# A gated-linear-attention and mixture-of-experts block: the batch turn rebuilt and unrolled

## The chip, the cores and the metric

The kernel runs on one core of one Trainium2 chip. The metric is the device time of one execution in microseconds (us). Of the core's engines this case uses five: TensorE (PE, with its weight loads shown apart as PEld), VectorE (DVE), ScalarE (ACT), GpSimd (POOL) and SyncE (SP), which here only issues DMAs.

## The reference

Eight batches of 512 tokens with 128 features go through a modulated attention layer and a modulated mixture of eight experts, of which two serve a token.

```python
h = layernorm(x) * (1 + ca) + sa
q, k, v = h @ Wq * 32**-0.5, h @ Wk, h @ Wv          # 4 heads: 32 features of q and k, 64 of v
g = log_sigmoid(h @ gk_w1 @ gk_w2 + gk_b) / 16
S = exp(g_t)[:, None] * S + k_t[:, None] * v_t[None, :]   # scan over the 512 tokens of a batch
o_t = q_t @ S
o = o * rsqrt(mean(o * o) + eps) * rms_w              # per head
x = x + ga * ((o * silu(h @ Wg)) @ Wo)
h = layernorm(x) * (1 + cb) + sb
w = softmax(h @ router_w.T), the two largest of eight, the others 0
x = x + gb * sum_e w_e * (gelu(h @ w1_e.T) @ w2_e.T)
```

ca, sa, ga, cb, sb and gb are rows of `silu(c) @ wmod`, one for each batch; ga and gb are kept at least 0.25 away from zero.

## The kernel before

All of it is written as one program for each engine, with semaphores between them; no scheduler moves anything. It has four stages.

**Setup.** Weights and inputs are loaded, the modulation is computed, and the first-layer expert weights are split in a high and a low part on DVE (`low_parts`).

**Turns.** Each engine has a written order of steps (`pipeline`), and one pass through it is a turn. A step's suffix says for which batch it works: in turn t, `+1` is batch t+1, `+0` batch t and `-1` batch t-1. So a batch is worked on in three turns: norm, projections, gates and decays (p1), attention scores, state and output (p2), second norm, routing and the scatter of rows to the experts (p3). Turns 2 to 5 run in a loop with two turns as its body, the others are written out.

A batch's 512 tokens are four chunks of 128, and a chunk is four sub-blocks of 32. `sums` (L729) gives the running sum of the log gates in each chunk; it multiplies by a `Restart` mask that is zero at each chunk's start. The scores of a sub-block are taken against decays relative to its own middle: for each of the four sub-blocks `differences` (L738) subtracts on DVE, ACT exponentiates (L536) and `keys` (L759) multiplies by K, over 32, 64, 96 and 128 columns of each chunk. Queries have their own exponentials (L541, L547), and the keys at a chunk's end theirs (L747, L764). Q, K and the rank-16 gate product UT are copied out of PSUM by ACT first (L498, L510, L492).

The two largest logits are found on DVE by comparing all 64 pairs (L862 to L881). The gate row ga of a batch is spread over the partitions by a small matmul each turn (L1162) and multiplied into Wo (L831).

**Blocks.** Rows are sorted by expert in DRAM. 39 blocks of 256 rows go through the expert layers; the first 16 need only batches 0 to 5 (`EARLY`). The last steps of batches 6 and 7 are written between the early blocks, in the string called the drain: a number there is an expert block, `fill` the first transposes and products. ACT changes its function table between exponentials, SiLU and GELU.

**Tail.** The two expert results of each token are loaded, added, multiplied by gb, added to X and stored.

## Time and profile before

| what | value |
|---|---|
| time, median of 3 executions | 478.79 us |
| the three executions | 471.23, 478.79, 478.82 us |
| span of the profiled execution | 466.7 us |
| time of the profiled execution | not given apart; the span is 4.5 us under the lowest of the three times and 12.1 us under the median |
| PE, PEld, DVE busy | 370.3, 306.3, 294.7 us |
| ACT, POOL busy | 263.2, 162.7 us |
| mean granted PE clock | 0.90 of full |

The span runs from the first to the last instruction of one profiled execution; what a time has beyond it lies before and after the program. Busy times are unions of an engine's instructions, so an engine that waits a little in each of many places shows a low share without a large gap anywhere.

### The profile page before, as it was taken

The numbers are of one execution on the slowest core, as the hardware profiler recorded it, in microseconds if no ns is written. First come the engines' busy times: TensorE is split into PE (matmuls) and PEld (weight loads), VectorE is DVE, ScalarE is ACT, GpSimd is POOL, SyncE is SP. The second block draws the span as 40 slices with busy tenths as digits, with TensorE's granted clock in tenths as the row PEclk, the third lists the DMA queues.
The fourth block names the chain that finished last, engine by engine and source line by source line (L and its number), as shares of the span: only waits on it lengthen the run. The fifth ranks groups of instructions, "written<-read, shape, count | busy, mean of one in ns | idle before, by whom it ended". The sixth has DMA issues, their size and how long they took to land. (4 is left out here: it accounts for less than half of the span.)

```text
span 466.7 us, 8503 instructions
## 1 busy us (share of the span) xinstructions
PE 370.3 (79%) x2362; PEld 306.3 (66%) x2363; DVE 294.7 (63%) x839; ACT 263.2 (56%) x570; POOL 162.7 (35%) x215
## 2 busy tenths in 40 slices
PE   3939689699699689689689675988998999999600
PEld 2226476387386466556556665978898999999600
DVE  4684676796796787787786787265553344334067
ACT  3583665845846836836926814575755656566200
POOL 4000000033033041051060060257688888876600
PEclk9988979979779799799799796999999999999855
DMA  7930000000000000000010012122254222221087
GB/s 230 279 123 2 0 0 1 1 15 32 1 24 24 2 29 17 0 33 13 0 34 14 1 41 63 48 59 80 65 151 121 81 81 79 72 71 36 9 318 222
DMA packets 27523, 28.80 MB, mean 62 GB/s; under 512 B 4414, under 2 KB 22225, under 8 KB 27361
## 3 DMA queue, kind: packets, MB, share of 16 engines
q1 hardware_dynamic: 22944, 19.92, 14.2%
q0 software_dynamic: 4544, 8.47, 5.5%
q8 instruction: 16, 0.26, 0.2%
q14 instruction: 19, 0.15, 0.1%
HBM read 16.62 MB, written 12.67 MB: 63 GB/s over the span
## 5 line engine op out<-in xcount | busy, mean ns | idle before, releaser
L418 POOL TENSOR_TENSOR PadP<-Id 128x1 f32<-128x1 f32 x47 | 11.0, 235 | 219.3 <-DVE SlotI L929 192.0
L1267 PE MATMUL ps<-W,G 128*128 x624 | 75.9, 275 | 0.0
L1267 PEld LDWEIGHTS ps<-W,G 128*128 128x128 f32 x624 | 73.1, 192 | 0.0
L430 POOL DMA_INDIRECT expert_rows<-HR,SlotI x64 | 63.8, 997 | 21.6 <-issue 21.2
L441 POOL DMA_INDIRECT expert_out<-YS,Ids x62 | 64.8, 1045 | 18.6 <-issue 16.4
L601 ACT ACTIVATE G<-ps 128x512 f32<-128x512 f32 x78 | 46.4, 599 | 10.4 <-PE ps L1255 5.1
L1253 PE MATMUL ps<-XThi,W1b 128*128 128x256 f32 x156 | 48.1, 309 | 3.3 <-DVE XTlo L1015 3.0
L1009 DVE CAST W1b<-W 128x1024 fp32r x39 | 27.7, 710 | 36.4 <-PE ps L1255 30.5
L1255 PE MATMUL ps<-XThi,W1b 128*128 128x256 f32 x156 | 44.7, 287 | 0.0
L1254 PE MATMUL ps<-XTlo,W1b 128*128 128x256 f32 x156 | 44.7, 287 | 0.0
L618 ACT ACTIVATE YS<-ps,Ids 128x128 f32<-128x128 f32 x62 | 19.5, 366 | 34.6 <-PE ps L1267 34.6
L773 DVE TENSOR_TENSOR PT<-ps,Causal 128x512 f32<-128x512 f32 x32 | 21.8, 682 | 25.4 <-PE ps L1128 25.4
L1128 PE MATMUL ps<-QB,KT 128*128 128x128 f32 x256 | 34.6, 292 | 1.1 <-ACT QB L554 1.1
L1144 PEld LDWEIGHTS ps<-VG,PT 128*128 128x128 f32 x256 | 33.1, 191 | 3.2 <-issue 1.8
L1113 PE MATMUL ps<-Wvg,HT 128*128 128x512 f32 x64 | 33.2, 644 | 1.6 <-ACT Sg L527 1.6
L1128 PEld LDWEIGHTS ps<-QB,KT 128*128 128x128 f32 x256 | 32.7, 207 | 2.0 <-ACT QB L554 1.5
L1178 PE MATMUL ps<-Id,O 128*128 128x128 f32 x64 | 13.9, 390 | 25.0 <-DVE O L823 25.0
L1253 PEld LDWEIGHTS ps<-XThi,W1b 128*128 128x128 f32 x156 | 30.5, 195 | 4.3 <-DVE XTlo L1015 4.3
L1144 PE MATMUL ps<-VG,PT 128*128 128x64 f32 x256 | 32.5, 270 | 0.3 <-DVE PT L773 0.3
L1187 PE MATMUL ps<-WoB,OT 128*128 128x128 f32 x128 | 27.5, 402 | 5.2 <-ACT OT L575 2.7
L1187 PEld LDWEIGHTS ps<-WoB,OT 128*128 128x128 f32 x128 | 25.7, 308 | 7.8 <-ACT OT L575 4.3
L1254 PEld LDWEIGHTS ps<-XTlo,W1b 128*128 128x128 f32 x156 | 30.5, 196 | 0.0
(206 smaller groups left out, 762.4 us busy)
## 6 DMA issues: line engine op xcount, KB each, us to landing
XR<-expert_rows SPq DMA_DIRECT2D x39, 130.0 KB
Y<-expert_out SPq DMA_DIRECT2D x8, 512.0 KB, 7.2
W<-in_w1T SPq DMA_DIRECT2D x1, 2048.0 KB, 10.6
W<-in_w2T SPq DMA_DIRECT2D x1, 2048.0 KB, 7.8
out<-X SPq DMA_DIRECT2D x8, 256.0 KB, 3.7
expert_rows<-PadRow SPq DMA_DIRECT2D x9, 130.0 KB, 2.8
expert_rows<-HR,SlotI POOLq DMA_INDIRECT x64, 2.3
expert_out<-YS,Ids POOLq DMA_INDIRECT x62, 2.3
```

The lines of the kernel that those rows point to most:

```text
L430: nc.gpsimd.indirect_dma_start(rows_dram, bass.IndirectOffsetOnAxis(ap=SlotI[u][:, k, c:c + 1], axis=0), HR[u][:, k, c, :], None, bounds_c ...
L441: nc.gpsimd.indirect_dma_start(y_dram, bass.IndirectOffsetOnAxis(ap=Ids[to][:, half, 0:1], axis=0), YS[to][:, half, :], None, bounds_check ...
L601: nc.scalar.activation(G[r % 2][:, k, :], bank_h(j, r)[n][:].rearrange("p (k t) -> p k t", k=KB), ACT.Gelu).then_inc(s["gelu"], 1)
L1009: v.tensor_copy(W1b[r % 2][:], W1[:, bass.ds(at, 1), :, :].rearrange("p o a n -> p (o a) n")).then_inc(s["w1_b"], 1)
L1113: mm((pjA, pjB)[c % 2][:], HT[:, c * P:(c + 1) * P], Wvg[:], start=True, stop=True).then_inc(s["vg_ps"], 1)
L1128: ins = mm(ps[:, :, i, :], KT[:, c, i, :], QB[:, :, t0:t0 + SUB], start=True, stop=True)
L1144: ins = mm(o[:, h * HV:(h + 1) * HV], PT[c % 2][:, h, :], VG[:, c, h * HV:(h + 1) * HV], start=(c == 0), stop=(c == 0 or h == H - 1), skip ...
L1187: ins = mm(psO[:, c * P:(c + 1) * P], OT[:, j, c * P:(c + 1) * P], WoB[:, j, :], start=(j == 0), stop=(j == 1))
L1253: mm(o, w1[0], XThi[r % 2][:], start=True, stop=False)
L1254: mm(o, w1[0], XTlo[r % 2][:], start=False, stop=False)
L1255: ins = mm(o, w1[1], XThi[r % 2][:], start=False, stop=True)
L1267: ins = mm(bank_y(j, r)[:, half * D:(half + 1) * D], G[r % 2][:, k, t], w2, start=(k == 0), stop=(k == KH - 1))
```

## The change

The turn is written anew on all engines, and nothing in the expert layers or the tail's arithmetic is touched. What it does:

- `gk_w1 @ gk_w2` is multiplied once at setup (`Wgl`), so the gates are one product of 128 by 512 for each batch; UT and its copy go. K and Q are no longer copied out of PSUM: DVE reads them there, times their decays.
- The running sums are four scans of 128 columns that add both terms of the gate at once (`scan`), without mask and without the addition ahead. They grow upwards now, so the exponentials' signs turn.
- Key decays are factored: one subtraction `Dif` and two exponentials (`EK`, `EQ`) relative to each sub-block's middle, and 64 factors for each partition (`Fx`, `Fe`) that carry a sub-block's keys to a later middle or to the chunk's end.
- ACT applies the first norm, in four instructions (`n1`), with a bias that DVE makes in one small one (`nb`).
- Routing takes DVE's sorted eight maxima and their positions straight from PSUM (`ra`); the softmax runs on the sorted values. The start of each expert's region sits in the count from the beginning.
- The router's weights stand beside the identity (`IdRw`), so one product gives logits and the transposed rows (`lb`); ACT copies these rows in two halves (`be`).
- ga and gb are spread over the partitions once, at setup, for all batches (`gate_rows`, `spread`, 8 products of 256 columns and 4 copies), instead of a matmul each turn and 8 products at the end.
- The low parts of the expert weights are made in turns 0 to 3, not ahead of turn 0, and the expert weights are loaded last.
- PSUM banks are given to steps anew, the orders are new, each engine's steps of batch t+2 (statistics, first norm) join the turn, and all turns are written out, without a loop.
- In the drain the steps of batch 7 stand up to three blocks earlier, and its scatter follows block 4, not block 5.

```diff
-    with eng.Fori(0, pairs) as i:
-        for j in range(2):
-            turn(i * 2 + (first + j), (first + j) % 2)
+    for t in range(-max(k for n, k in steps), B - min(k for n, k in steps)):
+        for name, k in steps:
+            if 0 <= t + k < B:
...
-            v.tensor_scalar(out[:, c, :], src[:, c, :], MV[:, k, c, 0:1], Rstd[:, k, c:c + 1],
-                            ALU.subtract, ALU.mult).then_inc(s[done], 1)
-        nc.scalar.copy(K[:], pjB[:].rearrange("p (c t) -> p c t", c=C)).then_inc(s["k_sb"], 1)
-        nc.scalar.copy(UT, pjA[0:LR, :]).then_inc(s["uT"], 1)
+        v.scalar_tensor_tensor(Nmr[:], MV[:, 0, :, 0], -1.0, Rstd[:, 0, :], ALU.mult, ALU.mult).then_inc(s["nmr"], 1)
+        for c in range(C):
+            ins = nc.scalar.activation(Xh[:, c, :], X[:, b, c, :], ACT.Identity, scale=Rstd[:, 0, c:c + 1], bias=Nmr[:, c:c + 1])
...
-        v.tensor_tensor(GL[:], GL[:], Ln1[:], ALU.add).then_inc(s["g16"], 1)
-        v.tensor_tensor_scan(Cum[:].rearrange("p c i s -> p (c i s)"), Restart[:].rearrange("p c t -> p (c t)"),
-                             GL[:], 0.0, ALU.mult, ALU.subtract).then_inc(s["cum"], 1)
+        for c in range(C):
+            t = slice(c * P, (c + 1) * P)
+            v.tensor_tensor_scan(Cum[:, c, :, :].rearrange("p i s -> p (i s)"), Ln1[:, t], Rl[:, t], 0.0,
+                                 ALU.add, ALU.add).then_inc(s["cum"], 1)
+        if 0 < b <= 4:
+            low(b - 1)
...
-        for i in range(NS):
-            ref = Cum[:, :, i, SUB // 2 - 1:SUB // 2].to_broadcast([P, C, SUB * (i + 1)])
-            v.tensor_tensor(KT[:, :, i, 0:SUB * (i + 1)], ref,
-                            Cum[:, :, 0:i + 1, :].rearrange("p c i s -> p c (i s)"), ALU.subtract).then_inc(s["difk"], 1)
-        v.tensor_tensor(ExpQ[:, 0, :].rearrange("p (c i s) -> p (c i) s", c=C, i=NS), Cum[:].rearrange("p c i s -> p (c i) s"),
-                        Cum[:, :, :, SUB // 2 - 1:SUB // 2].rearrange("p c i s -> p (c i) s").to_broadcast([P, C * NS, SUB]),
-                        ALU.subtract).then_inc(s["difq"], 1)
-        v.tensor_tensor(ExpQ[:, 1, :].rearrange("p (c t) -> p c t", c=C),
-                        Cum[:, :, NS - 1, SUB - 1:SUB].to_broadcast([P, C, P]),
-                        Cum[:].rearrange("p c i s -> p c (i s)"), ALU.subtract).then_inc(s["difq"], 1)
+        v.tensor_tensor(Dif[:].rearrange("p (n s) -> p n s", s=SUB), Cum[:].rearrange("p c i s -> p (c i) s"),
+                        ref.rearrange("p c i o -> p (c i) o").to_broadcast([P, C * NS, SUB]), ALU.subtract).then_inc(s["dif"], 1)
+        v.tensor_tensor(Fx[:, :, 0:3, :], src.rearrange("p c (o i) -> p c o i", o=1).to_broadcast([P, C, 3, NS]),
+                        ref[:, :, 1:NS, :].to_broadcast([P, C, 3, NS]), ALU.subtract).then_inc(s["fd"], 1)
+        v.tensor_tensor(Fx[:, :, 3, :], src, Cum[:, :, NS - 1, SUB - 1:SUB].to_broadcast([P, C, NS]), ALU.subtract).then_inc(s["fd"], 1)
...
-            k = KT[:, :, i, 0:SUB * (i + 1)]
-            nc.scalar.activation(k, k, ACT.Exp, scale=1.0 / GATE_NORM).then_inc(s["expk"], 1)
-            nc.scalar.activation(ExpQ[:, k, :], ExpQ[:, k, :], ACT.Exp, scale=1.0 / GATE_NORM).then_inc(s["expq"], 1)
-        nc.scalar.activation(ExpB[:], Cum[:], ACT.Exp, scale=1.0 / GATE_NORM).then_inc(s["expb"], 1)
+        nc.scalar.activation(EK[:], Dif[:], ACT.Exp, scale=1.0 / GATE_NORM).then_inc(s["expk"], 1)
+        nc.scalar.activation(EQ[:], Dif[:], ACT.Exp, scale=-1.0 / GATE_NORM).then_inc(s["expq"], 1)
+        table(LOG)
+        nc.scalar.activation(Fe[:], Fx[:], ACT.Exp, scale=1.0 / GATE_NORM).then_inc(s["fx"], 1)
+        nc.scalar.activation(Fst[:], Cum[:, :, :, SUB // 2 - 1], ACT.Exp, scale=-1.0 / GATE_NORM).then_inc(s["fx"], 1)
...
-        for i in refs:
-            k = KT[:, :, i, 0:SUB * (i + 1)]
-            v.tensor_tensor(k, k, K[:, :, 0:SUB * (i + 1)], ALU.mult).then_inc(s["ktil"], 1)
-        v.tensor_tensor(KE[:], K[:], ExpQ[:, 1, :].rearrange("p (c t) -> p c t", c=C), ALU.mult).then_inc(s["ktil"], 1)
+        v.tensor_tensor(kdiag, bK[:].rearrange("p (c i s) -> p c i s", c=C, i=NS),
+                        EK[:].rearrange("p (c i s) -> p c i s", c=C, i=NS), ALU.mult).then_inc(s["khat"], 1)
+        for i in range(1, NS):
+            v.tensor_tensor(KT[:, :, i * P:i * P + i * SUB].rearrange("p c (j s) -> p c j s", s=SUB), kdiag[:, :, 0:i, :],
+                            Fe[:, :, i - 1, 0:i].rearrange("p c (j o) -> p c j o", o=1).to_broadcast([P, C, i, SUB]),
+                            ALU.mult).then_inc(s["koff"], 1)
+        v.tensor_tensor(KE[:], kdiag[:, 0:C - 1], Fe[:, 0:C - 1, NS - 1, :].rearrange("p c (j o) -> p c j o", o=1).to_broadcast([P, C - 1, NS, SUB]),
+                        ALU.mult).then_inc(s["ke"], 1)
...
-        v.tensor_tensor(QE[:], Q[:], ExpQ[:, 0, :], ALU.mult).then_inc(s["qe"], 1)
-        v.tensor_tensor(QS[:], Q[:], ExpB[:], ALU.mult).then_inc(s["qs"], 1)
+        v.scalar_tensor_tensor(QE[:], bQ[:], float(HK ** -0.5), EQ[:], ALU.mult, ALU.mult).then_inc(s["qe"], 1)
+        v.tensor_tensor(QS[:], QE[:, P:].rearrange("p (c i s) -> p c i s", c=C - 1, i=NS),
+                        Fst[:, 1:, :].rearrange("p c (i o) -> p c i o", o=1).to_broadcast([P, C - 1, NS, SUB]),
+                        ALU.mult).then_inc(s["qs"], 1)
...
-        v.tensor_tensor(Rk[:, 0, :, :, :], other, mine, ALU.is_gt).then_inc(s["rk01"], 1)
-        v.tensor_tensor(Rk[:, 1, :, :, :], other, mine, ALU.is_equal).then_inc(s["rk01"], 1)
-        v.tensor_tensor(rk[1], rk[1], bf, ALU.mult).then_inc(s["route"], 1)
-        v.tensor_tensor(rk[0], rk[0], rk[1], ALU.add).then_inc(s["route"], 1)
-        v.tensor_reduce(Sm[:, 2, :, :].rearrange("p c e -> p (c e)"), Rk[:, 0, :, :, :].rearrange("p c e j -> p (c e) j"),
-                        axis=AX.X, op=ALU.add).then_inc(s["rk4"], 1)
+        for c in range(C):
+            wait(dve, "row_h", 2 * b + c // 2 + 1)
+            v.max(Top[:, c, :], lg[c]).then_inc(s["top"], 1)
+        for c in range(C):
+            wait(dve, "top", C * b + c + 1)
+            v.max_index(At[:, c, :], Top[:, c, :], lg[c]).then_inc(s["at"], 1)
+        wait(dve, "at", C * b + C)
+        v.tensor_tensor(Sel2[:], At[:, :, 0:TOP].rearrange("p c (k o) -> p k c o", o=1).to_broadcast([P, TOP, C, E]),
+                        IotaE[:].rearrange("p (o q e) -> p o q e", o=1, q=1).to_broadcast([P, TOP, C, E]),
+                        ALU.is_equal).then_inc(s["sel2"], 1)
...
-        h2 = bank_back(b)[:].rearrange("p (o c d) -> p o c d", o=1, c=C).to_broadcast([P, TOP, C, D])
-        nc.scalar.copy(HR[u][:, :, :, 0:D], h2).then_inc(s["row_h"], 1)
+        nc.scalar.copy(HR[u][:, :, 2 * j:2 * j + 2, 0:D], h2).then_inc(s["row_h"], 1)
...
-        v.tensor_copy(PickB[:], Id[0:B, bass.ds(b, 1)].to_broadcast([B, P])).then_inc(s["silu_b"], 1)
-        mm(psT[:, 0:D], PickB[:], RowsAll[:, 0, :], start=True, stop=True).then_inc(s["rows_ps"], 1)
+        for b in range(B):
+            ins = mm(bGate[b // 2][:, b % 2 * 2 * D:(b % 2 + 1) * 2 * D], PickAll[:, b, :], Wmod[0:B, 0:2 * D], start=True, stop=True)
+            v.tensor_copy(Gate[:, :, 2 * i:2 * i + 2, :],
+                          bGate[i][:].rearrange("p (b j d) -> p j b d", b=2, j=2)).then_inc(s["gate"], 1)
...
-            ins = mm(psT[:, c * E:(c + 1) * E], H2T[:, c * P:(c + 1) * P], Rw[:], start=True, stop=True)
-            ins = nc.tensor.transpose(bank_back(b)[:, c * P:(c + 1) * P], H2T[:, c * P:(c + 1) * P], Id[:])
+            ins = mm(bLg[j][:, c * LW:(c + 1) * LW], H2T[:, t:t + P], IdRw[:], start=True, stop=True)
...
-        "p1_stats+1 p2_mask0+0 p2_wob+0 p1_norm+1 p2_mask1+0 p2_state+0 p2_out01+0 p3_norm-1 "
+        "qe:0 qs:0 st1:2 kt:0 x2:-1 st2:-1 mk0:0 sta:0 mk1:0 n2:-1 stb:0 wob:0 mk2:0 nb:2 scan:1 fd:1 "
```

On DVE, in a turn of the middle, the decays of keys and queries. Before (KT holds the keys of the four sub-blocks, ExpQ the exponentials of the queries and of the chunk's end):

```order
L744 TENSOR_TENSOR ExpQ<-Cum 128x512
L747 TENSOR_TENSOR ExpQ<-Cum 128x512
L853 COPY LG<-ps 128x32
L823 TENSOR_TENSOR O<-O,Ms 128x1024
L223 REGISTER_ALU
L759 TENSOR_TENSOR KT<-KT,K 128x4x32
L223 REGISTER_ALU
L759 TENSOR_TENSOR KT<-KT,K 128x4x64
```

Now, at the seam of two turns (`khat` is L785, `on` L861):

```order
L785 TENSOR_TENSOR KT<-ps,EK 128x16x32
L861 TENSOR_TENSOR O<-O,Ms 128x1024
L800 TENSOR_TENSOR KE<-KT,Fe 128x384
L808 SCALAR_TENSOR_TENSOR QE<-ps,EQ 128x512
L814 TENSOR_TENSOR QS<-QE,Fst 128x384
L792 TENSOR_TENSOR KT<-KT,Fe 128x4x32
L792 TENSOR_TENSOR KT<-KT,Fe 128x4x64
L792 TENSOR_TENSOR KT<-KT,Fe 128x4x96
L873 TENSOR_TENSOR X<-ps,X 128x512
```

The output's normalisation stands behind one key product of the next batch, which reads PSUM, and ahead of all its other work.

On DVE, the routing of batch t-1. Before:

```order
L862 TENSOR_TENSOR Xh<-LG 128x256
L863 TENSOR_TENSOR Xh<-LG 128x256
L864 TENSOR_REDUCE R<-LG 128x4
L868 TENSOR_TENSOR Xh<-Xh,Before 128x256
L223 ISA
L870 TENSOR_TENSOR Sm<-LG,R 128x32
L223 REGISTER_ALU
L873 TENSOR_TENSOR Xh<-Xh 128x256
L223 REGISTER_ALU
L875 TENSOR_REDUCE Sm<-Xh 128x32
L879 TENSOR_SCALAR Sel<-Sm 128x4x8
L881 TENSOR_SCALAR Sel<-Sm 128x32 x2
```

Now:

```order
L852 TENSOR_TENSOR O<-ps,Sg 128x512
L880 MAX Top<-ps 128x8 x4
L883 MAX_INDEX At<-Top,ps 128x8 x4
L885 TENSOR_TENSOR Sel<-At,IotaE 128x64
L888 COPY Sel<-Count 128x8
L890 TENSOR_TENSOR Sel<-Sel 128x4x8
L894 SCALAR_TENSOR_TENSOR Count<-FromCarry,Sel 128x40
L768 TENSOR_TENSOR Dif<-Cum 128x512
```

Five 256-column instructions and the small ones around them give way to eight on eight columns; the routing moved behind the first half of the output gate.

On PE, the output's transposes and projection (`to0`, `to1`, `pr`). Before:

```order
L1213 MATMUL ps<-Id,H2T 128x128 x4
L1178 MATMUL ps<-Id,O 128x128 x8
L223 REGISTER_ALU
L1187 MATMUL ps<-WoB,OT 128x128 x8
L223 ISA
L223 REGISTER_ALU
L1152 MATMUL ps<-Id,KE 128x128 x3
```

Now:

```order
L1101 MATMUL ps<-HT,Wk 128x512
L1119 MATMUL ps<-Wvg,HT 128x512
L1092 MATMUL ps<-HT,Wq 128x512
L1119 MATMUL ps<-Wvg,HT 128x512
L1196 MATMUL ps<-IdRw,O 128x128 x4
L1127 MATMUL ps<-IdRw,KE 128x128 x3
L1196 MATMUL ps<-IdRw,O 128x128 x4
L1119 MATMUL ps<-Wvg,HT 128x512
L1205 MATMUL ps<-WoB,OT 128x128 x8
L1155 MATMUL ps<-VG,KEt 128x256 x2
L1077 MATMUL ps<-IdRw,Xh 128x128 x4
```

The transposes and the projection of batch t-1 moved past the turn's seam, behind and between four 512-column projections of batch t.

## Rows read from the trace of the kernel before

**Rows 1.** The page's first line.

```profile
span 466.7 us, 8503 instructions
```

**Rows 2.** Busy time by stage: window, length, five engines (instructions), PE clock, DMA.

```profile
0.00:22.56 22.56, 14.36 (x28) 5.79 (x29) 10.96 (x33) 8.97 (x21) 5.79 (x26) 1.00 0.82 249
22.56:49.39 26.83, 19.43 (x89) 13.19 (x89) 18.22 (x42) 16.34 (x34) 0.44 (x1) 0.87 0.16 67
49.39:81.02 31.63, 25.34 (x131) 18.20 (x131) 21.86 (x59) 20.43 (x42) 0.00 (x0) 0.89 0.00 1
...
148.19:182.10 33.91, 27.46 (x148) 20.11 (x146) 26.15 (x80) 21.67 (x45) 8.03 (x9) 0.90 0.05 16
...
215.87:249.75 33.88, 27.58 (x148) 20.44 (x147) 26.23 (x80) 21.66 (x45) 8.03 (x9) 0.90 0.05 16
249.75:289.25 39.50, 27.43 (x162) 22.86 (x162) 31.48 (x96) 20.14 (x44) 8.08 (x9) 0.84 0.10 28
289.25:353.69 64.44, 58.47 (x483) 57.26 (x483) 33.77 (x118) 38.79 (x85) 38.54 (x47) 0.97 0.29 80
353.69:437.94 84.25, 84.25 (x735) 84.13 (x736) 31.76 (x69) 49.70 (x120) 65.42 (x85) 1.00 0.26 72
437.94:466.73 28.79, 1.92 (x16) 1.73 (x16) 15.92 (x24) 0.60 (x2) 3.82 (x5) 0.54 0.63 219
```

**Rows 3.** Waits in the turn 148.19 to 182.10: total us, times, longest.

```profile
PE ps L1178 <- DVE O L823: 3.5, 1, 3.5
...
DVE PT L773 <- PE ps L1128: 3.2, 2, 3.0
DVE O L823 <- ACT Ms L571: 2.8, 1, 2.8
...
DVE O L813 <- ACT OT L564: 0.8, 1, 0.8
```

**Rows 4.** DVE by shape: count | busy us, mean ns | idle before.

```profile
L729 DVE TENSOR_TENSOR_SCAN Cum<-Restart,GL 128x512 f32<-128x512 bf16 x8 | 10.1, 1261 | 0.3
...
L759 DVE TENSOR_TENSOR KT<-KT,K 128x512 f32<-128x512 f32 x8 | 5.5, 683 | 0.0
...
L686 DVE TENSOR_SCALAR Xh<-X,MV,Rstd 128x128 f32 x16 | 4.6, 374 | 0.0
...
L759 DVE TENSOR_TENSOR KT<-KT,K 128x384 f32<-128x384 f32 x8 | 4.4, 551 | 0.0
...
L862 DVE TENSOR_TENSOR Xh<-LG 128x256 f32<-128x256 f32 x8 | 3.3, 418 | 0.1
...
L759 DVE TENSOR_TENSOR KT<-KT,K 128x128 f32<-128x128 f32 x8 | 2.3, 284 | 0.0
L891 DVE TENSOR_TENSOR_SCAN Count<-FromCarry,Sel 128x40 f32<-128x40 f32 x8 | 1.9, 242 | 0.3
...
L853 DVE COPY LG<-ps 128x32 f32<-128x32 f32 x8 | 1.5, 182 | 0.0
```

**Rows 5.** PE in the timeline: start us, length us, what.

```profile
158.24 1.97 PE L1178 MATMUL ps<-Id,O 128*128 128x128 f32 x8 [3.51 <-DVE O L823]
...
160.88 3.47 PE L1187 MATMUL ps<-WoB,OT 128*128 128x128 f32 x16 [0.68 <-ACT OT L575]
...
174.32 1.03 PE L1092 MATMUL ps<-HT,W1k 128*16 128x512 f32 x2
...
183.40 1.01 PE L1205 MATMUL ps<-Rw,H2T 128*128 128x8 f32 x8
...
300.83 2.03 PE L1187 MATMUL ps<-WoB,OT 128*128 128x128 f32 x16
```

**Rows 6.** Busy time in a short window.

```profile
158.20:160.85 2.65, 1.97 (x8) 1.57 (x8) 2.65 (x7) 2.33 (x7) 0.00 (x0) 0.50 0.00 0
```

**Rows 7.** ACT by line.

```profile
L618 ACT ACTIVATE YS<-ps,Ids 128x128 f32<-128x128 f32 x62 | 19.5, 366 | 34.6 <-PE ps L1267 34.6
...
L521 ACT ACT_TABLE_LOAD x8 | 10.3, 1283 | 0.1
```

928 lines of the change are left out of this document (488 added, 440 removed), and 6 rows, old and new, of the table min_val.

## The prediction, made before the changed kernel ran

> **What bounds the kernel now.** I first cut the span of 466.7 us [rows 1] into stages by the starts of the eight running sums on DVE, which come once in a turn, and read the windows between them [rows 2]. Ahead of the first lie 22.6 us. The seven distances to the eighth are 26.8, 31.6, 33.2 and four times 33.8 to 33.9, together 227.2 us. Then 39.5 us pass until the first expert block's first product, 64.4 us with 16 early blocks and the last steps of two batches, 84.3 us with 23 late blocks, in which PE is busy all the time at full clock, and 28.8 us of tail. The change is about the turns: 227.2 + 39.5 us, 57% of the span.
>
> A middle turn takes 33.9 us, of which PE is busy 27.5, DVE 26.2 and ACT 21.7 [rows 2]. No engine is full, so the turn is set by engines that wait for one another. DVE waits 6.8 of its missing 7.7 us in four places: 3.2 for scores, 2.8 for the root of the output norm, which on ACT stands behind the change back from the SiLU table (1.28 us) [rows 7], and 0.8 for a square; PE waits 3.5 for the normalised output that comes out of this [rows 3]. PE then pays a second time: right after that wait its clock is granted at half, 0.50 (1.2 GHz) in the window from 158.20 [rows 6], and the eight transposes and sixteen projection instructions take 1.97 and 3.47 us; at full clock the sixteen take 2.03 [rows 5]. Taking the transposes at half of theirs, the dip costs 1.0 + 1.4, with the small ones beside them about 2.6 us. So PE has 24.9 us of work at full clock in a turn.
>
> **The change part by part, for one middle turn.**
>
> DVE, removed: the gate addition, two query-and-end subtractions, KE and QS, five instructions of 0.68 us (3.4); the 512-column sum 1.26; the key differences and products, four of each at 0.28, 0.42, 0.55 and 0.68 (3.9); the first norm's four of 0.37 (1.5); five comparisons and sums over 256 columns at 0.42 (2.1); some eight small ones of 0.18 to 0.22 (1.7) [rows 4]. Together 13.9 us in 32 instructions. Added: `Dif` and the key product from PSUM 1.4, three factor products of 0.28, 0.42 and 0.55 (1.25), KE and QS on 384 columns 1.1, four sums of 128 columns, and small ones: two for the factors 0.4, `Nmr` 0.2, three in the routing 0.6, eight maxima and positions. Two prices aren't in the trace. A sum of 128 columns: by the line through 40 columns (0.24) and 512 (1.26) it is 0.43, so four are 1.7; bounds are 1.26, if only columns counted, and 2.0. A maximum or position over eight logits: the nearest row is the copy of 32 from PSUM, 0.18 [rows 4]; eight are 1.4, between 0.8 and 2.5, since a position may take two passes. Sum 8.1 us in 25 instructions. Neighbours on DVE overlap by some 0.08 us, so seven fewer instructions give 0.5 less: net -5.3, and DVE goes from 26.2 to 20.9 us. Turns 0 to 3 carry in addition the low parts of the expert weights, 1.9 us each, which stood ahead of turn 0 and between its steps.
>
> ACT, removed: copies of UT, Q and K, 1.8; four key exponentials, 1.8; the exponential of the sum, 0.6; the row copy of 1.0. Added: two half copies, 1.2; two more small exponentials, 0.4; four of the first norm at 0.37 [rows 7], 1.5. Net -2.1: 21.7 to 19.6 us. Two table loads stay, but the load back now stands behind the root of the output norm, which comes at the turn's start, and ahead of the second norm's.
>
> PE, removed: the rank-16 product 0.9 (two instructions of 512 columns end 1.03 after their start [rows 5]), the gate row 0.3, logits 1.0 [rows 5], rows back 0.6. Added: the fused logits and rows, eight instructions of 136 columns, 1.05. Net -1.8: 24.9 to 23.1 us at full clock.
>
> Now the order. A wait at the head of a queue holds all behind it, so I walked one turn with these durations and 0.1 to 0.2 us for each hop between engines. Time 0 is DVE's key product of batch t. Output norm of t-1 until 1.9, KE 2.4, queries 3.1, QS, statistics of t+2 and factor products to 5.7. On PE the transposes of t-1, waiting for the norm while three projections run ahead of them, end at 3.2; ACT copies until 3.6, then KEt and the four head copies of the queries until 6.6, which PE's first scores need; the projection of t-1 runs meanwhile (3.7 to 5.6), so DVE finds it ready for x2. DVE waits about 0.4 for the first scores, 0.6 for the second norm's root behind the table load, and 1.0 for the square of the first output half, which on ACT stands behind the row copies. The 3.2 and the 2.8 us of before have no such place: the sums of squares are followed on DVE by routing and the next keys, under which ACT takes the root. That gives 20.9 + 2.0 us plus some 1.5 for chained small instructions, about 24.4 us. PE, 23.1 of it at full clock, is nearly as full. It still waits for the norm's result, now some 1.5 us, and I expect that the clock dips in some turns or for part of a dip: a dip that covers work as before costs 2.6. I take half of it and call the turn **26 us**.
>
> The rest: the three first distances shrink in the same ratio (26/33.9 = 0.77) to 20.6, 24.3 and 25.5; four times 26 is 104. The low parts, partly in DVE's waits, cost 3.5. Together 177.9 instead of 227.2: **-49.3 us**. After the eighth sum DVE has no next batch, so it saves the share of its work that is gone but has the table of blocks between; by the ratio 30.4, by my walk 36; I take 34: **-5.5**. Ahead of the first sum a serial chain through rank-16 product and low parts goes, and 8 spreading products of 256 columns with 4 copies come; I take **-0.5**, bounds -3 and +4. Early blocks: rows back and small steps, **-1.5**; the late blocks are PE's and stay. The late blocks' first load waits for eight padding writes in SP's queue, in the same distance from block 12 as before, so routing batch 7 sooner brings nothing. Tail: 0; the 8 products that go there lay under the last scatters. Sum -56.8, so 409.9 of span, and on the median 478.8 - 56.8 = **422 us**. Had the profiled execution been like the lowest one, with 4.5 us around the span, it would be 414; the range covers it.
>
> One rule is weighed against a row. The turns 2 to 5 are a loop, the one after it is written out; both take 33.8 to 33.9 us [rows 2], so the trace shows no price of the branch and I give unrolling nothing, either way. The Trainium skill, "Runtime: NRT & Kernel Launch", section Instruction fetch mechanics, says that a taken branch to a target outside the fetched pages stalls the engine, and that kernels therefore prefer full unrolling; by it each pass of the loop would win something here, and the sum would be lower by that.
>
> **The rivals.**
>
> *The clock never falls* (0.24). If PE's gaps are short enough, every turn takes the 24.4 us of the walk: 1.6 less in seven turns, 11 us: 411. For it: PE at 23.1 of 24.4 us would be as full as in the early blocks, where the clock is 0.97 [rows 2]. Against: the norm still comes late to PE.
>
> *The dip stays and hits full work* (0.20). PE has 23.1 us of work, and a dip of the same length over busy stretches costs up to 3.4; with 1.5 of waits the turn is 28: 422 + 7 x 2 = 436. For it: every middle turn of before has one [rows 2, 6]. The Trainium skill, "TensorE: Matmul & The Clock Gate", section HAM oscillation, describes this: a loop that leaves PE waiting in each pass is throttled in each pass. By that rule this rival would be the forecast; the trace before agrees with it, a dip in each turn behind the 3.5 us wait.
>
> *The turn becomes one closed chain* (0.04; slower). Keys from PSUM, output norm, transposes, copy, projection, x2, statistics, root behind a table load, second norm, transposes, copy, logits, row copy, routing, positions, next keys: 16 hops on three engines, each step of batch t-1 between steps of t, closed once a turn. Their own durations make about 19.3 us. Each hop lies behind other work in a fixed order. If a hop waits 1.1 us on average, the turn is 37: seven turns 22 us longer than before, 500 us. It decides from some 0.9 us a hop. For it: before, one such wait of 2.8 us drew one of 3.5 after it. Against: every engine has some 5 us less to queue.
>
> *The work removed was cover* (0.04; same). The turn stays near 33 because waits grow where instructions went: 473. Against: three of four DVE waits of before stand right behind steps that moved.
>
> **How the numbers follow.** Forecast 0.48 at 422; the rivals 0.24, 0.20, 0.04, 0.04. A kernel of this kind can be told from no change at about 2%, 9.6 us. The turn's bounds from the unknown prices are -1 and +1.6 us, so the forecast's own range is 412 to 435. The range reaches the neighbours on both sides: **404 to 444**. Faster by over 2%: 0.92, with 0.04 each for the other two.
>
> **What would show it.** Distances of the first of four sums 25 to 27 us in the middle turns; DVE busy 21 of them, PE 23 to 26, ACT 19 to 20; no DVE wait over 1.5 us; the maxima at 0.1 to 0.25 us; late blocks at 84 us and a tail at 28 to 29 as before. Wrong would be: a PE clock of 0.5 in long stretches, a wait of several us for the normalised output, or the first sum later than 26 us.

## The result, and the profile after

The changed kernel takes 396.86 us (median of 5 runs, 395.89 to 398.77) where the kernel before took 472.81 (median of 5, 471.23 to 478.82). The ratio is 0.843, 95% interval 0.839 to 0.848; two executions of the kernel before, 478.79 and 478.82, belong to a slower state of the chip and stay out of it. The sign was forecast, the size was not: 422 us was said, with a range that began at 404. The profiled execution has a span of 396.9 us and a time of 398.77.

The page of the changed kernel, its first line and the busy times (share of the span, instructions):

```profile
span 396.9 us, 8434 instructions
PE 332.8 (84%) x2300; PEld 286.6 (72%) x2301; DVE 252.2 (64%) x812; ACT 246.6 (62%) x563; POOL 170.3 (43%) x212
```

Its stages, cut as in [rows 2]: at the starts of the running sums (now the first of four scans), at the first expert product, the first late block and the last product. Window, length, five engines (instructions), PE clock, DMA share, GB/s:

```profile
0.00:22.79 22.79, 14.48 (x37) 9.53 (x39) 8.71 (x40) 10.29 (x28) 5.57 (x23) 1.00 0.86 264
22.79:39.36 16.57, 15.47 (x70) 9.95 (x68) 11.09 (x34) 12.95 (x27) 0.00 (x0) 1.00 0.20 82
39.36:62.11 22.75, 21.49 (x125) 16.02 (x124) 19.65 (x57) 17.38 (x39) 0.00 (x0) 0.92 0.01 1
109.05:132.52 23.47, 21.86 (x139) 16.89 (x139) 22.15 (x81) 19.53 (x45) 9.18 (x9) 1.00 0.07 24
132.52:156.33 23.81, 21.94 (x142) 17.32 (x142) 20.49 (x79) 19.77 (x46) 9.17 (x9) 1.00 0.08 24
179.37:217.97 38.60, 28.51 (x183) 23.59 (x182) 28.91 (x111) 19.24 (x45) 10.36 (x11) 0.92 0.10 28
217.97:283.98 66.01, 60.04 (x475) 59.05 (x476) 30.61 (x108) 38.87 (x84) 42.81 (x51) 0.92 0.29 83
283.98:368.10 84.12, 84.12 (x736) 83.94 (x734) 30.99 (x68) 50.13 (x121) 61.97 (x80) 1.00 0.24 68
368.10:396.90 28.80, 0.01 (x1) 0.00 (x0) 15.97 (x24) 0.62 (x2) 3.88 (x5) 0.57 0.63 219
```

Two things are to be seen. All of the gain lies between the first and the eighth running sum: 156.6 us where it was 227.2 [rows 2]. A middle turn takes 23.5 us, PE is busy 21.9 of them, and its granted clock is 1.00, the full 2.4 GHz. Everything behind the eighth sum gained nothing: 38.6 and 66.0 us are together 104.6, and were 103.9 before.

The waits of PE and DVE in the middle turn 109.05 to 132.52 (total us, times, longest):

```profile
PE ps L1196 <- DVE O L861: 1.1, 1, 1.1
DVE X L873 <- PE ps L1205: 0.6, 1, 0.6
PE ps L1236 <- DVE Count L894: 0.4, 1, 0.4
DVE PT L824 <- PE ps L1146: 0.2, 1, 0.2
```

Of DVE's 6.8 us in four waits [rows 3] 0.8 are left in this turn, and PE's wait for the normalised output is 1.1 where it was 3.5. This turn also carries a low part of the expert weights on DVE. In the next one, 132.52 to 156.33, which carries none, DVE waits 1.6 us more, for the first output square (ACT's Sq).

The new instructions, by shape (count | busy us, mean ns):

```profile
L757 DVE TENSOR_TENSOR_SCAN Cum<-Ln,Rl 128x128 f32<-128x128 f32 x32 | 10.9, 403 | 0.0
L880 DVE MAX8 Top<-ps 128x8 f32<-128x8 f32 x32 | 3.2, 159 | 6.6 <-ACT HR L605 6.6
L883 DVE FIND_INDEX8 At<-Top,ps 128x8 uint32<-128x8 f32 x32 | 4.7, 166 | 0.0
L883 DVE MATCH_VALUE_LOAD At<-Top,ps 128x8 f32 x32 | 2.3, 73 | 0.0
L494 ACT ACTIVATE Xh<-X,Nmr,Rstd 128x128 f32<-128x128 f32 x32 | 13.1, 484 | 0.0
```

### The profile page after: what moved, and what is told of

Its sections match the earlier page's. It is cut to its first block, busy times and chain, and to the rows that moved or that the text cites. A ratio compares the mean times of both kernels' runs of the same rounds, so it can differ in the third digit from the quotient of the medians.

```text
span 396.9 us, 8434 instructions
## 1 busy us (share of the span) xinstructions
PE 332.8 (84%) x2300; PEld 286.6 (72%) x2301; DVE 252.2 (64%) x812; ACT 246.6 (62%) x563; POOL 170.3 (43%) x212
## 3 DMA queue, kind: packets, MB, share of 16 engines
q1 hardware_dynamic: 22832, 19.92, 16.6%
## 4 chain that ended last, share of the span: by engine, by line
PE 61%; DVE 22%; issue 8%; ACT 4%; DMA 2%; DVEq 1%; POOL 1%; SPq 0%; POOLq 0%; ACTq 0%
PE ps L1279 17%; PE ps L1146 5%; PE ps L1265 5%; PE ps L1267 4%; PE ps L1266 4%; PE ps L1205 4%; PE ps L1119 4%; PE ps L1181 2%; PE ps L1196 2%; DVE PT L824 2%; DVE Ms L856 2%; DVE O L861 2%; PE ps L1069 2%; PE ps L1248 2%; PE ps L1155 2%
## 5 line engine op out<-in xcount | busy, mean ns | idle before, releaser
L420 POOL DMA_INDIRECT expert_rows<-HR,SlotI x64 | 72.2, 1128 | 21.2 <-issue 21.2
L1279 PE MATMUL ps<-W,G 128*128 x624 | 78.8, 281 | 0.0
L1279 PEld LDWEIGHTS ps<-W,G 128*128 128x128 f32 x624 | 76.0, 198 | 0.0
L408 POOL TENSOR_TENSOR PadP<-IdRw 128x1 f32<-128x1 f32 x47 | 10.8, 230 | 144.6 <-DVE HR L908 128.4
L1000 DVE CAST W1b<-W 128x1024 fp32r x39 | 27.4, 702 | 38.0 <-PE ps L1267 33.6
L1265 PEld LDWEIGHTS ps<-XThi,W1b 128*128 128x128 f32 x156 | 30.2, 194 | 9.6 <-issue 5.7
L1181 PEld LDWEIGHTS ps<-VG,PT 128*128 128x128 f32 x256 | 32.3, 193 | 6.6 <-issue 3.3
L1119 PE MATMUL ps<-Wvg,HT 128*128 128x512 f32 x64 | 36.1, 647 | 0.7 <-issue 0.7
L1267 PEld LDWEIGHTS ps<-XThi,W1b 128*128 128x128 f32 x156 | 30.2, 194 | 0.0
L1006 DVE TENSOR_TENSOR XTlo<-ps,XThi 128x256 fp32r<-128x256 f32 x39 | 16.5, 424 | 16.7 <-ACT XThi L630 16.7
L824 DVE TENSOR_TENSOR PT<-ps,Causal 128x512 f32<-128x512 f32 x32 | 21.9, 684 | 5.9 <-PE ps L1146 5.9
```

The costliest lines, as they stand in the source:

```text
L420: nc.gpsimd.indirect_dma_start(rows_dram, bass.IndirectOffsetOnAxis(ap=SlotI[u][:, k, c:c + 1], axis=0), HR[u][:, k, c, :], None, bounds_c ...
L824: v.tensor_tensor(PT[c % 2][:], bSc[c][:].rearrange("p (h t) -> p h t", h=H), cm, ALU.mult).then_inc(s["pt"], 1)
L1119: mm(bV[c][:], HT[:, c * P:(c + 1) * P], Wvg[:], start=True, stop=True).then_inc(s["vg_ps"], 1)
L1181: ins = mm(o, PT[c % 2][:, h, :], VG[:, c, h * HV:(h + 1) * HV], start=(c == 0), stop=(c == 0 or h == H - 1), skip_group_check=True)
L1265: mm(o, w1[0], XThi[r % 2][:], start=True, stop=False)
L1267: ins = mm(o, w1[1], XThi[r % 2][:], start=False, stop=True)
```

## The experiments

Sixteen kernels ran. Times are medians; the ratio is to the kernel before, run in the same group on the same chip (its medians there: 470.0 to 471.0). The changed kernel's ratio is 0.843. "Turn" is the distance of two running sums in the middle of the profiled run. Where two values stand, the first is of turns that hold a low part and the second of the next turn, which holds none; the changed kernel has 23.5 and 23.8.

The changed kernel was not run again in these groups, so a difference to it compares two ratios, and some intervals overlap with its 0.839 to 0.848. What a step is worth is therefore read from the distances in the profiles. The two first distances are the least steady: 39.3 us together in the changed kernel, and 36.9 to 39.2 in four kernels whose edits act later in the turn or behind the eighth sum (softmax's end, root, table, drain).

| kernel | time, us | ratio (95%) | turn, us |
|---|---|---|---|
| before, PE filled | 472.0 | 1.004 (0.998 to 1.009) | 34.0 |
| before, unrolled | 470.6 | 1.003 (1.000 to 1.007) | 33.6 to 33.7 |
| late norm | 425.0 | 0.903 (0.895 to 0.912) | 27.9 |
| late norm, filled | 415.4 | 0.883 (0.875 to 0.892) | 26.3 |
| extra PE product | 401.3 | 0.855 (0.851 to 0.859) | 24.2, 24.5 |
| extra DVE copy | 399.9 | 0.850 (0.846 to 0.854) | 23.8 to 24.2, 23.5 |
| low parts in front | 401.7 | 0.853 (0.851 to 0.856) | 23.5, 23.8 |
| first norm on DVE | 401.1 | 0.851 (0.847 to 0.855) | 24.4, 23.5 |
| table later | 392.6 | 0.836 (0.832 to 0.840) | 23.5 |
| gates by DMA | 390.7 | 0.831 (0.827 to 0.836) | 23.5 |
| softmax's end later | 393.6 | 0.838 (0.833 to 0.843) | 23.0 |
| root of batch 7 later | 394.2 | 0.837 (0.833 to 0.842) | 23.5 |
| drain as before | 392.7 | 0.833 (0.830 to 0.836) | 23.5 |
| the four together | 379.5 | 0.806 (0.804 to 0.809) | 23.0 |
| with the exponential later | 378.4 | 0.805 (0.803 to 0.808) | 23.0 |
| with the positions later | 378.6 | 0.805 (0.803 to 0.808) | 23.0 |

### Does the half clock cost what I gave it?

Before, PE filled:

```diff
+                wait(pe, "pt", C * b + C)
+                if not last(b):
+                    for n in range(3):
+                        mm(psS0[:], Id[:], Wvg[:], start=True, stop=True)
                 wait(pe, "onrm", b + 1)
```

> The kernel before, with three products of 512 columns (about 1 us each at full clock) put on PE just ahead of its wait for the normalised output (3.5 us in each middle turn). They write into the bank that the transposes then overwrite, and nothing reads them. Theory A (the half clock follows from that wait, and costs about 2.5 us a turn on the path): the eight transposes take 1.0 to 1.2 us where they took 1.97, the sixteen projection instructions 2.0 where they took 3.5, the middle turn goes from 33.9 to about 31.4, and the time falls by 15 to 18 us. Theory B (the clock falls for another reason, or the dip lies beside DVE's work and is off the path): the turn stays at 33.9, the time within 3 us.

Four rows of PE's timeline in the turn 182.06 to 216.06, whose clock is 0.95 in the mean (0.90 before):

```profile
192.10 1.09 PE L1181 MATMUL ps<-Id,O 128*128 128x128 f32 x8 [0.93 <-DVE O L823]
194.20 2.05 PE L1190 MATMUL ps<-WoB,OT 128*128 128x128 f32 x16 [1.01 <-ACT OT L575]
...
202.18 0.45 PE L1162 MATMUL ps<-Wmod,PickB 8*128 8x128 f32 x2 [1.87 <-DVE PickB L779]
202.56 2.93 PE L1170 MATMUL ps<-VG,KEt 128*128 128x256 f32 x6
```

A "dip" is here a stretch in which PE's granted clock falls to half. The dip behind the wait is gone, as said: transposes 1.09 us for 1.97, projection 2.05 for 3.47 [rows 5]. The turn is still 34.0 us. What PE won, it waited for again. The gate row's product needs a small copy from DVE (PickB), and PE comes to it at the same place in the turn with or without the dip, 20.1 us after the running sum filled and 20.3 in the kernel before:

```profile
168.44 0.46 PE L1162 MATMUL ps<-Wmod,PickB 8*128 8x128 f32 x2 [1.53 <-issue]
168.82 1.56 PE L1170 MATMUL ps<-VG,KEt 128*128 128x256 f32 x6
```

(These two are of the kernel before, turn 148.19 to 182.10; there DVE's copy ended at 168.34, just ahead of the product.) DVE adds the projection to X 16.1 us into the turn filled and 16.2 before, so the slow projection came just in time. Filled, a shorter dip fell later in the turn, 2.93 us for six instructions that take 1.56 before, and within 6 us PE had made that up. So in the kernel before the dip lay beside DVE's work. My sentence "PE then pays a second time" read a true row wrongly: the clock fell, and nobody waited for it. Theory B.

In the changed kernel the same question, with the normalisation moved to a late place in the order of DVE:

```diff
-                "qe:0 qs:0 st1:2 kt:0 x2:-1 ...
+                "qe:0 qs:0 st1:2 on:-1 kt:0 x2:-1 ...
-                "... khat:1 on:0 ke:1"
+                "... khat:1 ke:1"
```

> The changed kernel, with DVE's output normalisation moved back in its order, behind the end keys, both query products and the statistics of the next batch (0.55, 0.69, 0.56 and about 1.3 us). PE's wait for it should grow from 1.15 to about 4.2 us in each middle turn. Theory A (a long wait there is what makes the clock fall, and the changed kernel escaped that): the wait of 4.2 us comes back with a half clock behind it, the projection's sixteen instructions take 3.5 us, and the turn grows from 23.5 to about 29 (3.1 of wait and 2.5 of dip): the time 35 to 40 us over that of the changed kernel, some 435. Theory B (no dip comes back, since the rest of the turn keeps PE busy): only the wait is paid, the turn is 26.6, the time some 418.

One turn as a window, and PE's timeline in it:

```profile
120.48:148.40 27.92, 23.34 (x139) 18.30 (x139) 22.25 (x81) 19.69 (x45) 9.07 (x9) 0.94 0.06 20
```

```profile
135.24 1.08 PE L1196 MATMUL ps<-IdRw,O 128*128 128x128 f32 x4 [4.11 <-DVE O L861]
136.76 1.06 PE L1196 MATMUL ps<-IdRw,O 128*128 128x128 f32 x4
137.62 1.54 PE L1119 MATMUL ps<-Wvg,HT 128*128 128x512 f32 x2
138.99 1.95 PE L1205 MATMUL ps<-WoB,OT 128*128 128x128 f32 x16
```

And with the wait filled (three products ahead of `wait(pe, "onrm", b + 1)`, as above, into the transposes' bank):

> The same late normalisation, with three products of 512 columns on PE inside the wait, which nothing reads. Theory A (the wait's length makes the dip): no half clock behind it, the turn about 26.6 us, and the time 15 to 18 us under that of the late normalisation alone. Theory B: no difference between the two.

The same two views of it:

```profile
115.29:141.63 26.34, 24.44 (x145) 18.05 (x145) 22.25 (x81) 19.54 (x45) 9.10 (x9) 1.00 0.07 22
```

```profile
125.78 2.74 PE L1192 MATMUL ps<-Wvg,IdRw 128*128 128x512 f32 x6
129.96 0.66 PE L1199 MATMUL ps<-IdRw,O 128*128 128x128 f32 x4 [1.45 <-DVE O L861]
```

With a wait of 4.1 us the dip comes back in every turn: four transposes take 1.08 us where they take 0.66 filled. Filled, the clock is 1.00 and the turn 26.3. So an unfilled wait brings the dip (theory A in its mechanism), and it costs 1.6 us here, not the 2.5 expected: it is over when the projection begins (1.95 us at full clock). The 3.0 us of wait cost 2.9. The times moved less than expected too: 425.0 us for some 435, and 9.6 us won by filling for 15 to 18. Behind the changed kernel's own wait of 1.1 us no dip follows. Between 1.1 and 4.1 us these runs give no fixed rule: below, one wait of 2.6 us is followed by a dip in one kernel and by none in another.

### Does the loop cost anything?

```diff
-            with eng.Fori(0, pairs) as i:
-                for j in range(2):
-                    turn(i * 2 + (first + j), (first + j) % 2)
-            for t in range(first + 2 * pairs, B - 1):
+            for t in range(first, B - 1):
```

> The kernel before, with the loop over turns 2 to 5 written out and nothing else changed. Theory A (the loop's branch costs nothing here, since the looped and the written-out turn both took 33.8 to 33.9 us): middle turns 33.9, time within 2 us. Theory B (a part of the changed kernel's gain beyond the forecast comes from having no loop): the turns fall by up to 1 to 2 us each, the time by 4 to 8.

Nothing that the time shows; the turns are 0.0 to 0.3 us shorter. Theory A.

### What sets the changed turn?

Extra PE product and extra DVE copy:

```diff
+                if c == 3 and b > 0:
+                    mm(bV[c][:], HT[:, c * P:(c + 1) * P], Wvg[:], start=True, stop=True)
```

> The changed kernel with one more product of 512 columns on PE (1.0 us at full clock, its result is overwritten by the same product again) ahead of the last value product of batches 1 to 7. Theory A (the turn is now set by PE's own work, 21.9 us, and its one wait of 1.15 us for the normalised output): the middle turn grows by about 1.0 us, from 23.5 to 24.5, the time by 6 to 7 us. Theory B (it is set by DVE, busy 22.2 of 23.5 us): the turn grows by 0.3 us or less, the time by 0 to 2 us. Theory C (a closed chain through both): something between, and both extra pieces cost.

```diff
+                if b < B - 1:
+                    wait(dve, "dum", b)
+                    v.tensor_copy(Dum[:], X[:, b, :, :].rearrange("p c d -> p (c d)")).then_inc(s["dum"], 1)
```

> The changed kernel with one more instruction of 512 columns on DVE in each turn (a copy into a tile that nothing reads, about 0.37 to 0.7 us) ahead of the output weights' product. Theory A (PE sets the turn): the middle turn stays at 23.5 us, the time within 1 us. Theory B (DVE sets it): the turn grows by the whole duration of the copy, the time by 3 to 5 us. Theory C: the turns with the low parts grow, those without stay.

The product added 0.7 us to every middle turn, by which PE's busy time grew too (22.6 for 21.9): theory A, though 1.0 was expected. The copy (0.42 us) added 0.3 to 0.7 in turns with a low part, and nothing where there is none (23.46, where the changed kernel has 23.81): theory C. The low parts in front:

```diff
-                if 0 < b <= 4:
-                    low(b - 1)
+                if b == 0:
+                    for n in range(4):
+                        low(n)
```

> The changed kernel with the four low parts of the expert weights (1.9 us each on DVE) all behind the first running sum of batch 0, ahead of its other steps, and none in turns 0 to 3. The forecast priced the low parts in the turns at 3.5 us together. Theory A (PE sets the turn and the low parts cost nothing there): the distances of the running sums in the middle stay at 23.5 us, the first distance grows by about 7 us, and the time rises by 6 to 8. Theory B (DVE sets the turns): each of turns 1 to 3 falls by up to 1.9 us, to 21.6, and the time changes by 2 us or less.

Its windows from the first to the fourth sum, and one of DVE's waits in the middle turn 89.81 to 113.29:

```profile
22.76:46.47 23.71, 17.95 (x70) 11.54 (x68) 18.20 (x43) 13.15 (x27) 0.00 (x0) 0.86 0.13 51
46.47:66.35 19.88, 19.68 (x125) 15.38 (x124) 17.93 (x55) 17.46 (x39) 0.00 (x0) 1.00 0.00 1
66.35:89.81 23.46, 21.59 (x139) 16.96 (x139) 20.48 (x78) 19.44 (x45) 9.01 (x9) 1.00 0.07 24
```

```profile
DVE O L853 <- ACT Sq L579: 1.7, 1, 1.7
```

DVE is busy 1.7 us less in the third distance, which is the same 23.46: the low parts fill a wait of 1.7 us for the first output square. In front they cost 7.1 us of the first distance, of which the second gives 2.9 back (its clock is 1.00, where the changed kernel has 0.92). So the low part in the second distance may cost something there; how much of the 2.9 us is the clock isn't shown. The first norm on DVE (in `nb`'s place four `tensor_scalar`, none on ACT):

> The changed kernel with the first norm back on DVE: four instructions of about 0.28 us each net (0.37 in the profile of the kernel before) in the place where DVE made the bias, and 1.65 us off ACT. Theory A (PE sets the turn): turns and time stay within 1 us. Theory B (DVE sets it): the turns grow by 1.0 to 1.2 us, the time by 7 to 8 us.

A turn with a low part and one without:

```profile
88.49:112.86 24.37, 21.85 (x139) 16.89 (x139) 23.07 (x82) 18.12 (x40) 9.18 (x9) 1.00 0.07 24
137.23:160.69 23.46, 21.59 (x139) 16.97 (x139) 21.44 (x80) 18.12 (x40) 9.17 (x9) 1.00 0.08 25
```

It costs 0.9 us in a turn with a low part and nothing without: neither theory whole. The turn is PE's: 21.9 us of work, 1.1 of wait for the normalisation and 0.4 for the count. DVE is just as full while it carries a low part: 0.4 us more there cost 0.3 to 0.7 and 0.9 cost 0.9, while without a low part neither costs anything.

The softmax's end moved behind the query products takes from that wait:

```diff
-                "qe:0 qs:0 st1:2 kt:0 ... rd:-1 rc:-1 khat:1 on:0 ke:1"
+                "qe:0 qs:0 rc:-2 st1:2 kt:0 ... rd:-1 khat:1 on:0 ke:1"
```

> The changed kernel with the softmax's last three small instructions on DVE (0.5 us) moved from ahead of the next key product and the output's normalisation to behind the query products. PE waited 1.15 us for the normalisation in each middle turn. Theory A (PE's work and this wait set the turn): the wait falls to 0.65, the middle turn from 23.5 to 23.0, the time by 3 to 4 us. Theory B (DVE's chain around the turn sets it, and the order of its pieces does not matter): the turn stays at 23.5.

The wait fell to 0.6 us and the turn by 0.5 to 22.96, as the sum of PE's work (21.9) and its waits (0.6 and 0.4) says. Theory A.

### Where did the gain behind the eighth sum go?

In the changed kernel, PE in the early blocks:

```profile
237.62 0.36 PE L1265 MATMUL ps<-XThi,W1b 128*128 128x256 f32 x1 [2.57 <-ACT G L623]
239.12 3.56 PE L1279 MATMUL ps<-W,G 128*128 x16
...
251.62 0.36 PE L1265 MATMUL ps<-XThi,W1b 128*128 128x256 f32 x1 [2.00 <-ACT G L623]
253.40 3.27 PE L1279 MATMUL ps<-W,G 128*128 x16
```

Twice PE waits for a GELU output. ACT works its steps in their written order, so a step whose input is late holds all behind it: ACT stood idle 3.2 us ahead of a root of batch 7 and 1.7 ahead of an exponential, and loaded two tables each time. Behind either wait of PE sixteen products soon run at half clock (3.56 and 3.27 us, 1.95 at full).

```diff
-                "... wob:7 mk2:7 mk3:7 ...", table ahead of n2:6
+                "... n2:6 stb:7 wob:7 mk2:7 table mk3:7 ..."
```

> The changed kernel with the early blocks' table on DVE (twelve small instructions, 2.95 us) moved from ahead of the second norm of batch 6 to between the third and the fourth masked scores of batch 7, where DVE waited 1.88 and then 2.32 us. PE waited 2.9 us for that norm in the stretch after the eighth running sum, which took 38.6 us against 34 in the forecast. Theory A (the table stands on the path of that stretch): 2 to 3 us come off it, and off the time. Theory B (the stretch is set by ACT or by the scatter of batch 5 and the first block's load): the wait moves to another place, and the time stays within 1 us.

```diff
-                "... ot0:7 ot1:7 1 r2:7 2 3 h2t:7 ..."
+                "... ot0:7 ot1:7 1 2 r2:7 3 h2t:7 ..."
```

> The changed kernel with ACT's root for batch 7's second norm behind block 2's steps, not ahead of them. In the profile ACT stood idle 3.2 us at this step's head, then loaded its table twice, and PE waited 2.6 us for the next GELU output and ran the next sixteen second-layer products at half clock (3.56 us for 1.95). Theory A (the wait at the head of ACT's queue makes the early stage longer than before): the early stage falls by 2 to 4 us, to 62 to 64, and so does the time. Theory B (the two table loads do it, in either place): within 1 us.

The table later took the stretch behind the eighth sum from 38.6 to 34.0 us and the root later took the early blocks from 66.0 to 63.4: theory A both times, with the table worth more than the 2 to 3 us expected. Both put a step where the kernel before has it. But not all of the 2.6 us is the root's. With the table later and the root left in place, the same wait of PE is not followed by a dip, and the early blocks take 64.4 us:

```profile
232.70 0.35 PE L1265 MATMUL ps<-XThi,W1b 128*128 128x256 f32 x1 [2.57 <-ACT G L623]
234.20 1.95 PE L1279 MATMUL ps<-W,G 128*128 x16
```

So some 1.6 us of the 2.6 hang on a dip that comes in one kernel and not in another behind the same wait, and about 1.0 is left for the root itself. The whole drain as before, with these two:

> The changed kernel with the steps between the early blocks where the kernel before has them: the table between the third and fourth masked scores, the root behind block 2, and the second norm's logits, row copies, routing and scatter of batch 7 one to three blocks later than in the changed kernel. Theory A (only the two steps at the head of a queue made the changed kernel's drain slow): as with those two edits alone, 396.9 - 4.3 - 2.7 = 389.9 us. Theory B (the later steps of batch 7 are better in their old places too, since PE has more products between them): below 388. Theory C (the earlier scatter is worth something): above 392.

392.7 us, not 389.9: theory C. The 389.9 is a sum, not a run, so it is better to compare profiles: from the first expert product to the last, this kernel takes 148.9 us, and the combination below, which has both edits and the changed kernel's other places, 146.1. In the changed kernel PE does not wait for the late blocks' first load; here it does. SP's queue in this kernel (start us, length us), the padding writes and the load behind them:

```profile
261.44 8.56 SPq L341 DMA_DIRECT2D expert_rows<-PadRow  x8
274.45 8.93 SPq L324 DMA_DIRECT2D XR<-expert_rows  x6
```

PE's timeline behind it:

```profile
276.60 0.69 PE L1248 MATMUL ps<-IdRw,XR 128*128 128x128 f32 x2 [2.35 <-DMA XR<-expert_rows]
```

The same wait in the kernel before, among PE's waits from 289.25 to 353.69:

```profile
PE ps L1236 <- DMA XR<-expert_rows: 1.6, 1, 1.6
```

So the sooner routing of batch 7 takes this wait away, and in the changed kernel the two steps at a head of a queue cost more than that.

### The gates by DMA, and all together

```diff
+            sp.wait_ge(s["rows_fin"], 1)
+            sp.dma_start(gate_dram.rearrange("b (j d) -> b j d", j=2), RowsAll).then_inc(s["gate_ps"], 16)
+            sp.wait_ge(s["gate_ps"], 16)
+            for j in range(2):
+                sp.dma_start(Gate[:, j, :, :], gate_dram[:, j * D:(j + 1) * D].rearrange("(o b) d -> o b d", o=1).to_broadcast([P, B, D])).then_inc(s["gate"], 16)
             sp.dma_start(W1[:, :, 1, :].bitcast(F32), w1T)
```

(and without `gate_rows`, `spread`, `PickAll` and the waits for them)

> The changed kernel with the gates of all batches spread over the partitions by DMA: the eight rows are written to DRAM and read back by all 128 partitions (1 MB), in place of 8 products of 256 columns, which take 7.2 us on PE ahead of the first value product, and 4 copies of 0.69 us on DVE, the last of which ends just ahead of the first running sum. Theory A (these products delay the first turn): the first running sum starts 4 to 5 us sooner, at about 18 us, and the time falls by as much. Theory B (the gates arrive too late by DMA, or the inputs' loads are delayed): what is won at the start is lost ahead of the first output weights' product, and the time stays within 1 us.

The first sum starts at 17.8 us, 5.0 sooner, and the time fell by about 6. Theory A; the other microsecond lies in the two first distances, which differ as much without this edit.

> The changed kernel with all four edits of the last group together: the table later, the gates by DMA, the softmax's end later, the root of batch 7 behind block 2. Theory A (the four lie in different stretches and add): 396.9 - 4.3 - 6.2 - 3.2 - 2.7 = 380.5 us. Theory B (a part of each was the spread of the first two turns, whose sum was 37.1 to 39.3 us in these runs): 383 to 386.

379.5 for 380.5: the pieces add (theory A). The exponential and the positions, on top of it:

```diff
-                "sex:7 4 5-15"
+                "4 sex:7 5-15"
-                "... 4 rc:7 rd:7 5 table2 ..."
+                "... 4 rd:7 5 rc:7 table2 ..."
```

> The combination, with batch 7's exponential on ACT behind block 4's steps, not ahead of them (ACT stood idle 1.7 us at its head in the changed kernel and PE then waited 2.0 us for GELU), and the softmax's end on DVE behind block 5. Theory A (as with the root: the idle head is the cost): 1.5 to 2.5 us under the combination. Theory B (the scatter of batch 7 comes later and the late blocks' first load with it): the early stage keeps its length or grows.

```diff
-                "k:0 v1:0 q:0 ... p3:0 v0:1 ps:-1"
+                "k:0 ps:-2 v1:0 q:0 ... p3:0 v0:1"
```

> The same with batch t-1's positions on PE behind the next batch's keys, not ahead of them, where PE waited 0.4 us for the count. Theory A (every wait on PE counts): the turn falls by 0.4 us, the time by 2 to 3. Theory B (DVE's slots, which stand ahead of the normalisation, then come later and PE's wait for the normalisation grows by as much): no change.

The exponential gave 1.1 us of the 1.5 to 2.5 expected, and 0.4 of them lie ahead of the first sum (17.3 for 17.7 us), where the edit does nothing; the ranges of the five executions overlap (378.7 to 379.9 and 378.3 to 379.5). The positions gave nothing: PE's wait of 0.7 for the count vanished and its wait for the normalisation became 1.5. That is theory B: with PE at 21.5 us of work in a turn of 23.0, what one wait gives up the other takes. The fastest kernel, by no more than the noise, is the one with the exponential later, 378.4 us, 0.805 of the time before. Its stages:

```profile
0.00:17.31 17.31, 9.23 (x24) 5.39 (x26) 5.44 (x35) 8.78 (x25) 5.57 (x23) 1.00 0.65 181
...
122.74:145.71 22.97, 21.60 (x139) 16.98 (x139) 20.53 (x79) 19.44 (x45) 8.01 (x9) 1.00 0.08 24
168.59:202.18 33.59, 27.59 (x183) 21.95 (x181) 28.66 (x111) 19.22 (x45) 10.50 (x12) 0.95 0.13 36
202.18:263.40 61.22, 58.45 (x475) 57.27 (x476) 30.07 (x108) 39.19 (x84) 42.06 (x50) 0.94 0.33 89
```

## Why the prediction was too cautious, point by point

**The sum.** The forecast's span was 409.9 and the profiled one 396.9: 13.0 off. The 13.0 are made of -21.3 in the turns (156.6 for 177.9), +4.6 behind the eighth sum (38.6 for 34), +3.1 in the early blocks (66.0 for 62.9), +0.7 ahead of the first sum (22.8 for 22.1) and -0.1 in the late blocks. The other 12.1 us between 422 and 396.9 are what I added around the span: the median of three runs lay 12.1 over the profiled span. The changed kernel's profiled run has 1.9 us around its span, and five runs of the kernel before have their median at 472.8, not 478.8. The step to say so was in the text, as 414; I took the wrong end of it. Even from 472.8 the forecast's 56.8 us give 416, so the base alone does not explain the miss: the medians differ by 76.0.

**What bounds the kernel** was half right. That DVE's waits and the output norm set the turn of before is still only read from its rows: no run takes one of these waits away there, and none parts the removed work from the new order. What is shown is that order alone counts for much: the normalisation at a later place makes the changed turn 27.9 us for 23.5. The dip of the clock did not set the turn: filled, it left 34.0.

**The turn, 26 us for 23.5, is the step that failed.** Through the four middle distances (104 said, 93.8 measured) and the three first ones, which were scaled from it, it makes 17.8 of the 21.3 us; the low parts make the other 3.5. Of the 2.5 us in a turn, 1.6 are the half dip that I added to the walk's 24.4, rounded up. The rival without it ("the clock never falls", 24.4 in a turn, 411 us) is what happened to the middle turns, and its reason held: PE is busy 21.9 of 23.5. Its 411 us were too high as well, by the base above and by what follows. "Against: the norm still comes late to PE" was true (1.1 us) and did not matter. The other 0.9 us are the walk's. On PE, which sets the turn, it had 23.1 us of work for 21.9. On DVE, in a turn without a low part, its 20.9 of work, 2.0 of waits and 1.5 for chained small instructions were 20.5, 2.5 (one of 1.7, over the 1.5 that I named as a limit) and 0.5, in the kernel with the low parts in front.

The Trainium skill, "TensorE: Matmul & The Clock Gate", section HAM oscillation, describes a loop that waits in each pass and starts each pass at the low clock. The late norm shows this (0.94 in the turn, 1.00 filled). In the changed kernel, with a wait of 1.1 us in each turn, the clock stays at 1.00.

**PE's work**, 23.1 said, is 21.9. Summed line by line its instructions fell by about 2 us beside the dip, for 1.8 said; the rest is that instructions that follow without a gap overlap, and now more of them do. **DVE**, 20.9 said, is 20.5 in a turn without a low part, and **ACT**, 19.6 said, is 19.5. The unknown prices were well bounded: four scans 1.6 us for 1.7, eight maxima and positions 1.6 for 1.4 (a position comes as two instructions, 73 and 166 ns). Two slips in the prediction's working change little: the instructions listed as removed from DVE are 31, not 32, and the price bounds give at most 1.4 us more in a turn, not 1.6. The first norm on ACT is dearer than I read, 484 ns each for 366. In the turns nobody waits for it; at the start PE waits 2.0 us for it, and with the first norm on DVE the first sum came at 21.5 us for 22.8.

**The low parts**, 3.5 us said, cost nothing from the third distance on: they lie in a wait of 1.7 us that DVE has without them. **The first three distances**, 70.4 said by a ratio, took 62.8. The ratio itself was sound: with the measured turn, 23.5/33.9, it gives 63.6. What was wrong is the 26 us in it.

**Behind the eighth sum** I saved by ratio and walk, and did not lay the new drain's order beside the old one. Two steps had moved to the head of a queue: the table ahead of the second norm, and ACT's root ahead of block 2. They cost 4.6 and 1.0 to 2.6 us. My price of 34 us is what the stretch takes with the table in its old place.

**"Routing batch 7 sooner brings nothing"** was wrong: the wait of 1.6 us for the late blocks' first load went, and with the old places it came back as 2.35 us.

**Unrolling**, given nothing, gave nothing (1.003, interval 1.000 to 1.007). The Trainium skill, "Runtime: NRT & Kernel Launch", section Instruction fetch mechanics, has a taken branch stall the engine when its target lies outside the fetched pages; whether this loop's target does, no run shows. In this loop of two long turns at most 0.3 us a turn could be its price.

**The rivals** on the slow side, the dip over full work, the closed chain and the cover, did not happen; late blocks (84.1) and tail (28.8) stayed, as said.
